# A decoder's ramps and ends reworked: first norm, cell, wide block and experts

## The chip, the cores and the metric

One core of one Trainium2 chip runs the whole program. The metric is the device time of one execution in microseconds (us); lower is better. Inputs and weights start in DRAM and the result goes back to DRAM.

## The reference, cut to what matters

Sixteen sequences of 64 rows with 128 features pass through two decoder layers. In outline, with `ln` a LayerNorm and `rms` its form without the mean:

```
# layer 0
y = x + attn(ln(x) * g_attn + b_attn)          # causal, 16 heads of 8; attn's output is also ctx
xs = ln(y) * g1 + b1; vs = 0
for _ in range(8):                             # "the cell"
    u  = tanh(ctx @ w_ctx + xs @ w_x + b_inl)
    vs = vs + 0.1 * (u - xs - vs)
    xs = xs + 0.1 * vs
y = y + xs; y = y + gelu_mlp(ln(y) * g2 + b2)
x = ln(x + y);  x = ln(x + local_attention(x, ctx_1024))
x = ln(x + ternary_conv_ffn(x))                # quantized rows and weights
# layer 1
x = ln(x + wide_attention(x))                  # 16 heads of 64: "the wide block"
x = ln(x + cross_attention(x, ctx_1024))       # the second block of attention
h = x + causal_attention(rms(x) * g1)          # "the third block": positions turned by cos and sin
f = rms(h) * g2
p = softmax(f @ w_router)                      # 8 experts; the two largest shares kept and scaled to sum 1
y = h + sum_e share_e * (silu(f @ wg[e]) * (f @ wu[e])) @ wd[e]
out = ln(x + y)
```

Everything is computed in fp32 or in forms that keep its precision. In the wide block and the experts each fp32 operand is split into a high and a low part, and a product is three TensorE matmuls of those parts.

## The kernel before, in words

The 1024 rows lie in 8 tiles of 128 (NT = 8); a half is 4 tiles (TH = 4) or 512 columns. There are two layouts: rows in `X`, `R`, `A`, and features (rows turned by TensorE) in `XT`. Each engine has its own instruction stream, written out by hand in the functions below, with semaphores between them; nothing reorders it, so the order inside each engine's function is the order of the work. A `joined_stages` group is one block in which several stages follow without a barrier; between blocks all engines meet, and the semaphores are cleared.

`load_inputs` (line 143) starts the loads on the queues of SyncE and ScalarE, sets constants on GpSimd, and, when all small loads are in, copies `identb` and `causal` to bf16 on GpSimd (lines 204 to 207) and turns the parameter rows on TensorE (line 226). `norm` (line 235) computes statistics and the variance on VectorE, the power -1/2 on GpSimd (line 316), applies it on VectorE (line 285), turns the tiles on TensorE (line 330) and stores features by ScalarE (line 342). With `spare` given TensorE first runs six bf16 matmuls whose result is unused (line 324).

`attend` is an attention over 8 tiles. Its last part projects, adds, takes statistics by groups of tiles (lines 725, 730), applies (line 754) and turns into features (line 971, ScalarE 649). `warm` is a number of unused matmuls ahead of that turn. `inner_steps` is the cell (line 1010 on): TensorE multiplies by `wx` (1006, 1012), ScalarE takes tanh (1045) and writes `pull` to PSUM (1039), VectorE makes `move` and `lag` (1087, 1094), GpSimd adds to the state (1071). Both halves alternate.

`wide_attention` starts with the projection of queries and keys from `XH` and `XL`, which the norm ahead of it writes.

`experts` has 16 units: expert e and half of the columns, u = 2e + half. On TensorE `up(u)` is three times (c = 0, 1, 2) a gate and a lift product, 6 matmuls a c (lines 1487 to 1489); `down(u)` is 9 matmuls into bank 6 + half. Between them ScalarE takes silu (2034), VectorE multiplies (2074), ScalarE writes the high part `PH` (2040), VectorE the low part `PL` (2078). `scale` (2088) multiplies by the routing share, GpSimd's `gather` (1949) adds to `acc`. TensorE waits in `up(u)` for silu and low of the unit before, and `down(u)` for `scale(u - 2)`. The routing runs beside: products with `wrout` (1992), softmax and the two largest (2116 to 2123), their indices (2125), the shares (2126 to 2134), a turn (1999), a ScalarE copy (2054), a store to DRAM and a load of each expert's row spread over the partitions (1923). At the end TensorE turns `acc` and the last `part` and sums them in one bank by products with the identity (2009, 2017), VectorE adds them to the residue (2148), and a `norm` with `out` follows.

## Time and profile before

| what | value |
|---|---|
| median of 3 runs | 481.37 us (480.1 to 481.93) |
| profiled execution | 482.41 us, its span 480.6 us |
| TensorE matmul (PE) busy | 412.3 us, 86% of the span |
| VectorE (DVE) busy | 340.5 us, 71% |
| ScalarE (ACT) busy | 292.8 us, 61% |
| GpSimd (POOL) busy | 187.6 us, 39% |
| mean granted TensorE clock | 0.959 |

The span runs from the first to the last instruction. Busy shares of a pipelined engine say how long something was in it, not that it ran at its peak. A row of the timeline gives start, duration (of a merged run with its count), engine, line, operation and in brackets the idle time before it and who ended it. PEld is TensorE's weight load, which overlaps its matmuls; a name with q (SPq, POOLq) is the engine's sequencer.

### The profile page before, as it was taken

To read this page: it belongs to the slowest core of one execution; us is meant where nothing else is said; L and a number is where in the kernel's file an instruction comes from. 1 tells how busy PE (TensorE), PEld (TensorE's weight loads), DVE (VectorE), ACT (ScalarE), POOL (GpSimd) and SP (SyncE) were. 2 spreads that over 40 slices of the span, in tenths; PEclk is the share of its full clock that TensorE was granted. 3 is DMA by queue.
4 is the path that set the end of the run, shared out by engine and by line. 5 is a ranking of instruction groups with operands and counts; after the bars stand their busy time and mean duration, and the time that the engine had idled before them with its cause. 6 is when DMAs were issued, how large, how long until landed. Compare 5 with 4: busy or idle time off the path is not lost. (4 is left out here: it accounts for less than half of the span.)

```text
span 480.6 us, 10798 instructions
## 1 busy us (share of the span) xinstructions
PE 412.3 (86%) x4186; PEld 284.6 (59%) x4186; DVE 340.5 (71%) x744; ACT 292.8 (61%) x542; POOL 187.6 (39%) x152
## 2 busy tenths in 40 slices
PE   2999789988956677989997879899969999999991
PEld 1556325464643454767776536646658788888880
DVE  3478598756986984556537659887868877777755
ACT  1688587637846663786765369548844666666630
POOL 5653195344411801363602174256221023444411
PEclk9999999999997887999999999999977999999997
DMA  3741000000000001200000000000003232221101
GB/s 93 199 131 27 0 0 3 0 2 1 1 3 0 0 1 24 56 3 19 23 1 9 3 0 3 1 1 2 3 3 98 90 94 94 94 93 44 45 1 44
DMA packets 23373, 15.74 MB, mean 33 GB/s; under 512 B 9541, under 2 KB 22042, under 8 KB 23322
## 3 DMA queue, kind: packets, MB, share of 16 engines
q1 hardware_dynamic: 22488, 14.69, 10.6%
q8 instruction: 33, 0.54, 0.5%
q10 hardware_dynamic: 834, 0.37, 0.3%
q14 instruction: 18, 0.15, 0.1%
HBM read 14.49 MB, written 0.56 MB: 31 GB/s over the span
## 5 line engine op out<-in xcount | busy, mean ns | idle before, releaser
L364 POOL TENSOR_TENSOR Kx<-KT,head_of 128x1024 f32<-128x1024 f32 x32 | 60.4, 1897 | 42.0 <-PE psum L814 27.6
L685 DVE TENSOR_REDUCE mx<-psum 128x16 f32<-128x1024 f32 x32 | 39.1, 1223 | 23.8 <-PE psum L814 23.8
L2074 DVE TENSOR_TENSOR psum<-psum,sg 128x512 f32<-128x512 f32 x48 | 33.4, 700 | 21.7 <-PE psum L1489 13.8
L2034 ACT ACTIVATE sg<-psum 128x512 f32<-128x512 f32 x48 | 28.6, 596 | 23.3 <-PE psum L1489 23.2
L580 ACT ACTIVATE Pr<-Pr 128x512 f32<-128x512 f32 x64 | 36.8, 624 | 6.1 <-DVE Pr L694 4.6
L1487 PE MATMUL psum<-XH,WH 128*128 128x512 f32 x96 | 38.9, 405 | 0.5 <-DVE PL L2078 0.5
L1489 PE MATMUL psum<-XH,WL 128*128 128x512 f32 x96 | 38.4, 400 | 0.0
L1488 PE MATMUL psum<-XL,WH 128*128 128x512 f32 x96 | 38.4, 400 | 0.0
L814 PE MATMUL psum<-Kx,QT 64*64 64x512 f32 x256 | 36.2, 640 | 0.9 <-ACT QT L346 0.9
L594 ACT ACTIVATE PT<-psum 128x512 f32<-128x512 f32 x64 | 34.7, 595 | 1.8 <-PE psum L838 0.4
L838 PE MATMUL psum<-identf,Pr 128*128 128x128 f32 x256 | 33.9, 275 | 1.9 <-ACT Pr L580 1.2
L1942 POOL TENSOR_TENSOR WL<-We,WH 128x1152 fp32r<-128x1152 f32 x6 | 16.1, 2682 | 48.3 <-ACT WH L2046 48.3
L2040 ACT ACTIVATE PH<-psum 128x512 fp32r<-128x512 f32 x48 | 28.5, 595 | 10.3 <-DVE psum L2074 10.3
L2078 DVE TENSOR_TENSOR PL<-psum,PH 128x512 fp32r<-128x512 f32 x48 | 32.9, 685 | 1.3
L316 POOL TENSOR_TENSOR nrstd<-nvar,minus_half 128x4 f32<-128x4 f32 x12 | 12.2, 1021 | 50.4 <-DVE nvar L280 50.0
L838 PEld LDWEIGHTS psum<-identf,Pr 128*128 128x128 f32 x256 | 28.5, 141 | 3.6 <-ACT Pr L580 3.0
L1821 DVE TENSOR_REDUCE mx<-psum 128x16 f32<-128x1024 f32 x8 | 9.8, 1225 | 29.3 <-PE psum L1655 29.3
L856 PEld LDWEIGHTS psum<-PT,Vx 128*32 128x32 f32 x1024 | 15.8, 109 | 23.9 <-issue 12.1
L694 DVE TENSOR_TENSOR Pr<-psum,mx 128x1024 f32<-128x1024 f32 x24 | 29.4, 1224 | 0.8
L562 POOL TENSOR_TENSOR rstd<-var,minus_half 128x4 f32<-128x4 f32 (+1 forms) x8 | 9.4, 1176 | 51.6 <-DVE var L748 25.4
L856 PE MATMUL psum<-PT,Vx 128*32 128x64 f32 x1024 | 20.9, 222 | 2.3 <-ACT PT L594 2.3
L1949 POOL TENSOR_TENSOR acc<-acc,part 128x512 f32<-128x512 f32 x12 | 15.5, 1295 | 17.8 <-DVE part L2088 17.8
(336 smaller groups left out, 1052.2 us busy)
## 6 DMA issues: line engine op xcount, KB each, us to landing
weight<-routing_rows SPq DMA_DIRECT2D x8, 512.0 KB, 4.3
We<-in_L_ffn_wg_dram SPq DMA_DIRECT2D x8, 192.0 KB, 2.5
We<-in_L_ffn_wu_dram SPq DMA_DIRECT2D x8, 192.0 KB, 2.6
We<-in_L_ffn_wd_dram SPq DMA_DIRECT2D x8, 192.0 KB, 3.9
QKr<-in_L_attn_w_qkv_dram SPq DMA_DIRECT2D x32, 32.0 KB, 1.9
ffw<-in_L_attn_ff_w_dram SPq DMA_DIRECT2D x2, 256.0 KB, 3.1
C<-in_ctx_dram SPq DMA_DIRECT2D x1, 512.0 KB, 4.7
bw<-in_L_ffn_w_dram SPq DMA_DIRECT2D x2, 256.0 KB, 3.9
```

Of the source, the lines that this page charges most:

```text
L364: return pool.tensor_tensor(ch["Kx"][:, t % 2, :, :], ch["KT"][:, tile_cols(t)].unsqueeze(1).to_broadcast([P, 8, P]), ch["head_of"][:, :]. ...
L580: act.activation(Pr[:, s, 8 * m:8 * m + 8, :], Pr[:, s, 8 * m:8 * m + 8, :], ACT.Exp, scale=-scale if zero_keys else scale).then_inc(exp_d ...
L594: act.activation(PT[:, s, 4 * m:4 * m + 4, :].rearrange("p h q -> p (h q)"), psum[:, 4 + m, :], ACT.Copy).then_inc(turned_kept, 1)
L685: dve.tensor_reduce(mx[:, s, :], scores_of(s), AX, ALU.max).then_inc(max_done, 1)
L814: mm = pe.matmul(psum[keys, 2 * s + r, :], QT[feats, tile_cols(2 * t + b, S)], Kx[feats, s, :, keys], start=not causal, stop=True)
L838: mm = pe.transpose(psum[:, 4 + m, i * P:(i + 1) * P], Pr[:, s, h:h + 2, :].rearrange("p h k -> p (h k)"), ch["identf"][:, :])
L856: mm = pe.matmul(psum[32 * g:32 * g + 32, 6 + s, at:at + 64], Vx[:, 2 * t + b, 4 * i + g, :], PT[:, s, 4 * i + g, 64 * b:64 * b + 64], sta ...
L1487: pe.matmul(out, lhs_high, rhs_high, start=start, stop=False)
L1488: pe.matmul(out, lhs_high, rhs_low, start=False, stop=False)
L1489: return pe.matmul(out, lhs_low, rhs_high, start=False, stop=stop)
L2074: dve.tensor_tensor(psum[:, HC + c, :], psum[:, HC + c, :], sg[:, c, :], ALU.mult).then_inc(prod_done, 1)
L2078: dve.tensor_tensor(PL[:, u % 2, c, :], psum[:, HC + c, :], PH[:, u % 2, c, :].bitcast(F32), ALU.subtract)\
```

## The change

Edits, in the order of the program:

- `load_inputs`: GpSimd's two copies become a function that the first norm calls behind its powers; TensorE runs three matmuls over `Vx` once GpSimd has set it, before it waits for the loads. The first norm has no fillers of its own.
- `inner_steps`: the first `lag` comes from VectorE, and no `pull` is written ahead of step 1; step 1 uses `lag` for both.
- The norm ahead of the wide block: five fillers behind the transposes (`fill=5`), and the Exp table asked for at its start (`table`).
- The third block: eight fillers (`warm=8`), ScalarE asks for the Silu table, and high and low parts `XH`, `XL` are made straight from PSUM (`parts`), before `XT`.
- `experts` joins the third block's group. The routing products stand behind the first c of unit 0; the routing's operations on ScalarE and VectorE are spread over units 0 to 2; the turn of the shares stands in unit 2, and scale(0), scale(1), scale(2) stand later. The sum of rows on GpSimd moves to units 8 and 9.
- The end of `experts`: the sum is turned by transposes of both halves and added on VectorE, `turn_last(0)` stands inside the last `down`, and the last norm is written out in `experts`, half by half.

```diff
@@ load_inputs @@
-            pool.wait_ge(loaded, all_loaded)
-            pool.tensor_copy(ch["identb"][:, :], ch["identf"][:, :]).then_inc(small_done, 1)
-            pool.tensor_copy(ch["causal"][:, :], ch["causalf"][:, :]).then_inc(small_done, 1)
-            pool.wait_ge(small_done, 9)
...
         def _(pe):
+            pe.wait_ge(small_done, 7)
+            ones = ch["Vx"][:, :, :, :].rearrange("p b h e -> p (b h e)")
+            for _n in range(3):
+                pe.matmul(psum[:, 4, :], ones[:, 0:P], ones[:, 0:512], start=True, stop=True)
             pe.wait_ge(loaded, all_loaded)
...
-            pe.wait_ge(small_done, 9)
-            pe.wait_ge(kept, 1)
...
@@ norm @@
+            if behind is not None:
+                behind[0](pool)
...
+                for _n in range(fill):
+                    pe.matmul(psum[:, spare, :], ch["identb"][:, :],
+                              ch["causal"][:, :].unsqueeze(1).to_broadcast([P, 8, S]), start=True, stop=True)
+                if behind is not None:
+                    behind[1](pe)
...
+                if table is not None:
+                    act.activation(ch["pad"][:, 0, 0:1], ch["unround"][:, :], table).then_inc(table_set, 1)
@@ attend @@
+            if parts is not None:
+                act.activation(ch["pad"][:, 0, 0:1], ch["unround"][:, :], ACT.Silu).then_inc(silu_ready, 1)
+                for half in range(2):
+                    act.wait_ge(x_turned, half + 1)
+                    act.activation(parts[0][:, cols(half)], psum[:, 4 + half, :], ACT.Copy, scale=par[:, gain:gain + 1])\
+                        .then_inc(x_high, 1)
...
+                    dve.scalar_tensor_tensor(out=parts[1][:, cols(half)], in0=psum[:, 4 + half, :], scalar=par[:, gain:gain + 1],
+                                             in1=parts[0][:, cols(half)].bitcast(F32), op0=ALU.mult, op1=ALU.subtract)\
+                        .then_inc(x_low, 1)
@@ inner_steps @@
-            for h in range(2):
-                act.activation(lag[:, h, :], half_of(xs, h), ACT.Copy, scale=-dt * dt).then_inc(lag_set[h], 1)
-                pulled(h, 0)
...
-                                         in1=pull[:, h, :], op0=ALU.mult, op1=ALU.add)\
+                                         in1=lag[:, h, :] if i == 1 else pull[:, h, :], op0=ALU.mult, op1=ALU.add)\
...
+            for h in range(2):
+                half_ready(dve, x_ready, h)
+                dve.tensor_scalar(lag[:, h, :], half_of(xs, h), -dt * dt, None, ALU.mult).then_inc(lag_set[h], 1)
@@ experts, TensorE @@
+                    if u == 0 and c == 0:
+                        route()
+                    if u == 2 and c == 1:
+                        turn_routing()
...
                 for c in range(HC):
+                    if u == UNITS - 1 and c == 1:
+                        turn_last(0)
...
+            def turn_sum():
+                for half in range(2):
+                    pe.wait_ge(summed, UNITS - 5 + half)
+                    pe.wait_ge(silu_done, HC * UNITS - 2 + half)
+                    for i in range(TH):
+                        mm = pe.transpose(psum[:, half, i * P:(i + 1) * P], acc[:, tile_cols(half * TH + i)], ch["identf"][:, :])
+                    mm.then_inc(acc_turned, 1)
...
             for u in range(2, UNITS):
                 up(u)
                 if u == 2:
                     pe.wait_ge(comb_kept, 1)
                 down(u - 1)
...
-            pe.wait_ge(silu_done, HC * UNITS)
-            turn_sum(0)
-            turn_last(0)
-            turn_sum(1)
+            turn_sum()
             down(UNITS - 1)
             turn_last(1)
@@ experts, ScalarE @@
                 high(u, 0)
-                if u == 1:
+                silu(u, 2)
+                if u == 0:
+                    exponentials()
+                high(u, 1)
+                if u == 2:
                     keep_routing()
-                silu(u, 2)
-                high(u, 1)
                 high(u, 2)
@@ experts, VectorE @@
+            for u in range(UNITS):
+                multiply(u, 0)
+                multiply(u, 1)
+                low(u, 0)
+                if u == 0:
+                    shifted_logits()
+                elif u == 1:
+                    share()
+                multiply(u, 2)
+                if u == 3:
+                    scale(0)
+                low(u, 1)
+                if u == 1:
+                    combine()
+                low(u, 2)
+                if u == 0:
+                    two_largest()
+                elif u == 3:
+                    scale(1)
+                elif u >= 4:
+                    if u == 4:
+                        scale(2)
                     scale(u - 1)
...
+            add_rows(0, acc_turned, 0)
+            add_rows(1, acc_turned, 0)
+            add_rows(0, turned, 1)
+            statistics(0)
             scale(UNITS - 1)
+            variance(0)
+            add_rows(1, turned, 1)
+            statistics(1)
+            variance(1)
+            apply(0)
+            apply(1)
@@ decoder @@
-            norm(nc, ch, R, X, XH, after=rows, spare=0, low=XL)
+            norm(nc, ch, R, X, XH, after=rows, spare=0, low=XL, fill=5, table=ACT.Exp)
...
-        with joined_stages(nc, ch):
-            rows = experts(nc, ch, ins["L1_ffn_wg"], ins["L1_ffn_wu"], ins["L1_ffn_wd"], R, X)
-            norm(nc, ch, R, X, out=out, after=rows)
+            experts(nc, ch, ins["L1_ffn_wg"], ins["L1_ffn_wu"], ins["L1_ffn_wd"], R, X, out, feat, low)
```

`shifted_logits`, `two_largest`, `share` and `combine` hold the routing's VectorE operations of before: the maximum and shift; sum, inverse, product, MAX8 and indices of the eight tiles; the indices as fp32, the sum of the two largest, its inverse and the two comparisons; the products, their sum and the shares.

## Rows read from the trace of the kernel before

**Rows 1.** The page: the chain that ended last by line, and the granted clock in 40 slices.

```profile
PE psum L1487 7%; PE psum L1488 7%; PE psum L1489 7%; PE psum L1992 1%; PE psum L2017 0%; PE psum L2009 0%; DVE psum L2074 0%; DVE PL L2078 0%; ACT PH L2040 0%; DVE X L285 0%; DVE at L2125 0%; POOLq L96 0%; POOL nrstd L316 0%; DVE nstats L274 0%; DVE part L2088 0%
...
PEclk9999999999997887999999999999977999999997
```

**Rows 2.** Timeline of the start: start us, us, engine, line, operation, out<-in, count.

```profile
4.42 0.67 POOL L201 MEMSET Vx<- 64x128 f32 x2
...
7.12 0.17 DVE L280 TENSOR_SCALAR nvar<-nmv 128x4 f32<-128x4 f32 x1
...
9.39 1.99 POOL L316 TENSOR_TENSOR nrstd<-nvar,minus_half 128x4 f32<-128x4 f32 x2 [0.33 <-POOL causal L206]
...
9.41 2.74 PE L324 MATMUL psum<-causal,identb 128*128 128x512 bf16 x6 [0.61 <-POOL causal L206]
...
13.04 1.63 ACT L342 ACTIVATE XT<-psum,params 128x512 f32<-128x512 f32 x2 [4.01 <-PE psum L330]
```

**Rows 3.** Timeline where the cell begins.

```profile
55.52 1.98 PE L1006 MATMUL psum<-XT,wx 128*128 128x512 f32 x4 [0.26 <-ACT XT L649]
...
58.43 1.22 ACT L1045 ACTIVATE psum<-psum,params 128x512 f32<-128x512 f32 x2
...
59.10 0.69 DVE L1087 SCALAR_TENSOR_TENSOR move<-psum,lag 128x512 f32<-128x512 f32 x1 [4.23 <-ACT psum L1045]
...
59.87 6.57 POOL L1071 TENSOR_TENSOR XT<-XT,move 128x512 f32<-128x512 f32 x5 [6.15 <-DVE move L1087]
```

**Rows 4.** Lines 2100 and 1953 alone: ns min/median/max, first and last start.

```profile
L2100 DVE TENSOR_TENSOR XL<-XT,XH x2: 1166/1460/1755, 359.9 to 361.0; 128x512 fp32r<-128x512 f32 x2
...
L1953 POOL TENSOR_TENSOR R<-R,X x2: 1274/1494/1715, 359.2 to 360.5; 128x512 f32<-128x512 f32 x2
```

**Rows 5.** Timeline where the wide block begins.

```profile
187.39 0.77 PE L1487 MATMUL psum<-XH,QKh 128*128 128x512 f32 x1 [1.88 <-PEq L96]
...
191.75 0.39 PE L1488 MATMUL psum<-XL,QKh 128*128 128x512 f32 x1
```

**Rows 6.** Timeline from the third block's end into the experts.

```profile
355.72 2.32 PE L971 MATMUL psum<-identf,A 128*128 128x128 f32 x8 [1.58 <-DVE A L754]
...
359.24 3.56 PE L1992 MATMUL psum<-wrout,XT 128*128 128x8 f32 x16 [1.20 <-PEq L96]
...
362.65 0.77 PE L1487 MATMUL psum<-XH,WH 128*128 128x512 f32 x1
...
363.62 1.28 ACT L2034 ACT_TABLE_LOAD   x1
...
364.46 0.65 DVE L2123 MAX8 top<-prob 128x8 f32<-128x8 f32 x8
```

**Rows 7.** Windows: us, busy (x) of PE, PEld, DVE, ACT, POOL, granted clock, DMA.

```profile
355.00:356.00 1.00, 0.28 (x2) 0.27 (x2) 0.93 (x8) 0.00 (x0) 0.46 (x1) 0.76 0.00 0
...
365.00:366.00 1.00, 1.00 (x4) 0.77 (x3) 0.41 (x3) 0.51 (x1) 0.00 (x0) 0.62 0.16 49
```

**Rows 8.** The chain of waits in order of time, one piece of it.

```profile
370.67 1.11 DVE at L2125 x8
```

**Rows 9.** Timeline of the routing's last operation, and of the experts' fourth unit.

```profile
373.78 0.29 DVE L2134 TENSOR_TENSOR comb<-pick,total 128x64 f32<-128x64 f32 x1
...
381.77 0.40 PE L1487 MATMUL psum<-XH,WH 128*128 128x512 f32 x1
```

**Rows 10.** The page's DMA issues: KB each, us from issue to landing.

```profile
weight<-routing_rows SPq DMA_DIRECT2D x8, 512.0 KB, 4.3
```

**Rows 11.** Timeline of the end.

```profile
463.67 1.05 PE L2009 MATMUL psum<-identf,acc 128*128 128x128 f32 x8
...
466.65 0.48 PE L1487 MATMUL psum<-PH,WH 128*128 128x512 f32 x1
...
469.79 1.16 PE L2017 MATMUL psum<-identf,part 128*128 128x128 f32 x8 [0.78 <-DVE part L2088]
...
474.44 2.36 DVE L285 TENSOR_SCALAR X<-R,nmv,nrstd 128x128 f32<-128x128 f32 x8
```

More of the change, by code:

```diff
@@ L1868, in _, with experts @@
             dve.wait_ge(added, 2)
-def experts(nc, ch, wg, wu, wd, rest, add):
+def experts(nc, ch, wg, wu, wd, rest, add, out, feat, low_ready, eps=1e-5):
     psum, XT, comb = ch["psum"], ch["XT"], ch["comb"]
@@ L1935, in _ @@
                 load_weight(e)
+            rows = out.rearrange("(t b) s d -> (b s) t d", b=2)
+            for half in range(2):
+                sp.wait_ge(normed, TH * (half + 1))
+                sp.dma_start(rows[:, half * TH:(half + 1) * TH, :], ch["X"][:, half * TH:(half + 1) * TH, :]).then_inc(stored, 16)
+            sp.wait_ge(stored, 32)
         @block.gpsimd
@@ L1949, in gather @@
                 pool.tensor_tensor(acc[:, cols(half)], acc[:, cols(half)], part[:, half, :], ALU.add).then_inc(summed, 1)
-            for half in range(2):
-                tiles = slice(half * TH, (half + 1) * TH)
-                pool.tensor_tensor(rest[:, tiles, :], rest[:, tiles, :], add[:, tiles, :], ALU.add).then_inc(rest_done, 1)
             split(2)
@@ L1958, in _ @@
                 gather(u)
-            pool.wait_ge(summed, UNITS - 4)
+                if u in (8, 9):
+                    tiles = slice((u - 8) * TH, (u - 7) * TH)
+                    pool.tensor_tensor(rest[:, tiles, :], rest[:, tiles, :], add[:, tiles, :], ALU.add).then_inc(rest_done, 1)
+            for half in range(2):
+                tiles = slice(half * TH, (half + 1) * TH)
+                pool.wait_ge(var_done, half + 1)
+                pool.tensor_tensor(rstd[:, tiles], var[:, tiles], ch["minus_half"][:, tiles], ALU.pow).then_inc(root_done, 1)
         @block.tensor
@@ L1989, in down, with turn_last @@
                 mm.then_inc(down_done, 1)
-            for t in range(NT):
-                mm = pe.matmul(psum[:, 7, t * NE:(t + 1) * NE], XT[:, tile_cols(t)], ch["wrout"][:, :], start=True,
-                               stop=True)
-            mm.then_inc(logits_done, 1)
+            def turn_sum():
+                for half in range(2):
+                    pe.wait_ge(summed, UNITS - 5 + half)
[3 more added lines that the diff above has]
+                    mm.then_inc(acc_turned, 1)
+            def turn_last(half):
+                pe.wait_ge(scaled, UNITS - 1 + half)
+                pe.wait_ge(added, half + 1)
+                for i in range(TH):
+                    mm = pe.transpose(psum[:, half, i * P:(i + 1) * P], part[:, half, i * P:(i + 1) * P], ch["identf"][:, :])
+                mm.then_inc(turned, 1)
             up(0)
@@ L2046, in weights_high, with exponentials @@
                 act.activation(WH[:, s, :], W[:, s, :], ACT.Copy).then_inc(w_high, 1)
-            for half in range(2):
-                act.activation(XH[:, cols(half)], XT[:, cols(half)], ACT.Copy).then_inc(x_high, 1)
-            act.wait_ge(chain, 2)
-            act.activation(prob[:, :, :], prob[:, :, :], ACT.Exp).then_inc(exp_done, 1)
+            def exponentials():
+                act.wait_ge(chain, 2)
+                act.activation(prob[:, :, :], prob[:, :, :], ACT.Exp).then_inc(exp_done, 1)
             def keep_routing():
@@ new lines, in combine @@
+            def combine():
+                own(*[dve.tensor_tensor(pick[:, k, :, :], pick[:, k, :, :], wide(top[:, :, k]), ALU.mult) for k in range(2)])
+                own(dve.tensor_tensor(pick[:, 0, :, :], pick[:, 0, :, :], pick[:, 1, :, :], ALU.add))
+                dve.tensor_tensor(comb[:, :, :].rearrange("p e t -> p t e"), pick[:, 0, :, :], wide(total[:, :]), ALU.mult)\
+                    .then_inc(comb_done, 1)
+            for u in range(UNITS):
[20 more added lines that the diff above has]
+                        scale(2)
@@ L2149, in add_rest, with statistics, variance @@
                                   ALU.add).then_inc(added, 1)
-            add_rest(0)
-            scale(UNITS - 1)
-            add_rest(1)
-            dve.wait_ge(added, 2)
-    return added, 1, 0
+            def statistics(half):
+                dve.wait_ge(added, 3 + half)
+                for t in range(half * TH, (half + 1) * TH):
+                    dve.bn_stats(stats[:, t, :], rest[:, t, :]).then_inc(stats_done, 1)
+            def variance(half):
+                tiles = range(half * TH, (half + 1) * TH)
+                part_of = slice(half * TH, (half + 1) * TH)
+                for t in tiles:
+                    dve.wait_ge(stats_done, t + 1)
+                    dve.bn_aggr(mv[:, t, :], stats[:, t, :]).then_inc(agg_done, 1)
+                dve.wait_ge(agg_done, TH * (half + 1))
+                dve.tensor_scalar(var[:, part_of], mv[:, part_of, 1], eps, None, ALU.add).then_inc(var_done, 1)
```

160 lines of the change are left out of this document (77 added, 83 removed).

## The prediction

> **What bounds the kernel now.** I read the page first: the chain that ended last names, after its many small pieces, only TensorE lines 1487 to 1489 with 7% each, and the granted clock is below full only in slices 12 to 15 and 29 and 30 [rows 1]. The three lines are the split products of the experts, and the reader is to see that the last quarter of the kernel is TensorE work at full clock, while before it one engine hands to the next. So an edit pays there only if it starts that run earlier, keeps it free of holes, or shortens what follows it. I then read the timelines at the five places that the change touches: start [rows 2], cell [rows 3, 4], wide block [rows 5], entry of the experts [rows 6 to 10] and end [rows 11]. The profiled execution took 482.41 us for a span of 480.6; the median of the runs shown, 481.37, is 1.04 below it. I sum against 482.41 and take the same difference off the median.
>
> **First norm: 2.0 us gained (1.0 to 2.6).** Now GpSimd makes its two powers at 9.39, behind the copies that need all loads, though the variances are there at 7.29 [rows 2]. TensorE runs six fillers in 2.74 us from 9.41, and the first features leave ScalarE's queue at 13.04. In the new order the powers run at about 6.1 and 7.4, one us each, and the normalised rows are done by 9.4. The bound becomes TensorE: three ones products, two instructions each, start when GpSimd's last set ends, 4.42 + 0.67 = 5.1. Such a 512-column fp32 instruction takes 0.43 at full clock (four in 1.98 [rows 3]), and I double it: TensorE is cold here, the page's clock notwithstanding, since six bf16 fillers in 2.74 are 0.43 each, as the 512-column products at half clock [rows 5]. Six times 0.85 gives 10.2; with the clock back for the last one, 9.8. Parameter turn 0.2, four transposes and landing 0.8 to 1.0, and the features start at 10.9 to 11.3: 2.0 sooner. If half clock lasts through the transposes it is 1.0 to 1.5; at full clock the loads (8.5) would bound and give up to 2.6. All behind is a chain and shifts along. The copies run in GpSimd's free time before it spreads keys.
>
> **Cell: 1.3 us gained (0.4 to 1.9).** Two of the four products are in at 56.5, yet the first tanh starts at 58.43, behind four ScalarE copies [rows 3]. Two of these go to VectorE (free then), two vanish: tanh at 56.6, 1.85 sooner. From there VectorE sets the pace, 1.33 a half step, GpSimd's 6.57 / 5 = 1.31 beside it. Against it: the first lag update now reads both inputs from SBUF instead of one from PSUM. The one place where VectorE has two SBUF inputs while GpSimd works takes 1.17 and 1.76 us for 512 columns, where the neighbours with one PSUM input take 0.69, and GpSimd's second add is stretched from 1.27 to 1.72 [rows 3, 4]: the two take turns. Here the first update starts 0.04 ahead of GpSimd and wins, the second waits for GpSimd's add: 0.55 lost, which leaves 1.3. At worst both wait (0.4 left), at best none.
> The Trainium skill ("SBUF — State Buffer", on the shared port pair) calls it an exclusive lock held for a whole instruction; by that rule the loss is up to a full 1.3 us add, by the rows 0.5 to 1.1.
>
> **Wide block: 0.6 us gained (0.8 lost to 1.8 gained).** Its first ten products run at 0.43 each, 187.39 to 191.75, instead of 0.23 [rows 5]; TensorE had sat idle for 1.88 us before. Five fillers behind the transposes close that hole. At half clock they take 5 x 0.43 from about 185.3 and hold the barrier, 0.7 late; if the clock then returns near 189.1, the eleventh product is 0.6 sooner. If it returns no sooner, 0.7 or 0.8 is lost; if it never drops, 1.8 is gained. The Exp table moves to where ScalarE is idle, hidden.
>
> **Experts' entry: 0.4 us lost (2.5 lost to 1.0 gained).** This is the part that I work out longest, for it looks like the gain and isn't. Removed: a barrier, two splits of XT, the eight-transposes' half clock (2.32 us for eight [rows 6]; the clock falls in 355 to 356 and is back in 365 to 366 [rows 7]), and 3.56 us of routing products ahead of the first expert product at 362.65. With eight fillers behind the projection (8 x 0.21, half of the cold 0.43, is 1.7, done at 355.9, when the first row is ready) the clock holds. Half 0 is turned at 356.7, its high part done at 357.4, its low part at 358.15: products start at 358.2, 4.4 us sooner, at 0.233.
> Then the chain of routing. TensorE, ScalarE (0.5 to 0.6 a tile) and VectorE (0.6 to 0.7) in their new orders:
> - Products of c 0, 16 routing products at full clock (1.75), logits read at 361.7. VectorE multiplies c 1 first (363.1), then shifts the logits (364.8); ScalarE's table goes to Exp and back, 1.28 each [rows 6], ending 365.6 and 368.1.
> - VectorE's two_largest starts at 367.6: three small operations 0.75, the eight MAX8 0.65, the index pairs 1.2 [rows 6, 8], so 370.2. TensorE has waited 0.9 for low(0,1).
> - Unit 1: lows at 372.3, 374.3 and 375.8, with share (0.85) and combine (0.95) between them; together these run 371.8 to 374.07 now [rows 8, 9]. TensorE waits 0.3, 0.6 and 0.1. The weights are turned at 375.3.
> - keep_routing now stands behind high(2,1): 378.2, where up(2) has ended at 376.9. TensorE waits 1.5 before down(1).
> - Unit 3: the weight rows land 1.8 + 4.3 us after 378.2 [rows 10], at 384.4; scale(0) stands behind multiply(3,2), which needs the last product of up(3), so it ends at 386.25, and down(2) starts at 386.3, 1.7 late, ending at 388.5.
> Before: up(3) starts at 381.77 [rows 9], and at 0.233 (351 products up to 463.67 [rows 9, 11]) down(2) ends at 388.07. So the 4.4 of head start is spent, with 0.4 more. Afterwards both run without holes. The bounds: half clock for 10 us (2.1 lost more), or VectorE 0.1 faster on each of its steps (1.0 gained).
> A rule that speaks against the change: the Trainium skill ("ScalarE: Activation LUTs", What ACT_TABLE_LOAD costs) gives each switch a drain on top of the load, 2.66 us in all. The row shows the load at 363.62, right behind Exp, and nothing like that behind it. By the page two_largest would start some 1.4 later, and the sum would be 1.4 us higher.
>
> **End: 3.4 us gained (2.8 to 3.8).** Before the last down, TensorE now turns both halves of the sum as identity products, eight in 1.05, waits for part and turns it: down(15) starts at 466.65, 2.98 behind 463.67 [rows 11]. New: eight transposes, 1.1, and down(15) at 464.75. The last half-0 turn (0.55) sits inside it, by then ready (its wait on the added sum ends 465.2). Last product 467.2 instead of 468.6; scale(15) ends 468.5; turn_last(1) costs 0.7 instead of 1.16 [rows 11], so the last add ends 469.95 instead of 471.7. Behind it stood both halves' statistics, two powers and eight applies to 476.80; half 0's are now done in VectorE's waits, leaving half 1's statistics 0.9, variance 0.5, power 1.1 and four applies 0.9: 473.4. Uncovered (half 0's statistics late) this costs 0.6. The rows' add on GpSimd, moved from the entry into units 8 and 9, has idle time there.
>
> **Sum.** 2.0 + 1.3 + 0.6 - 0.4 + 3.4 = 6.9: 482.41 becomes 475.5, the median 481.37 becomes 474.5.
>
> **Rivals.**
> - *The entry's chain is longer* (table drains, or the clock falls in its holes of 1.5 us): 3 more, 477.5. For it: clock lost at 355 after a gap of that size [rows 6, 7]. Against: it stays full through the cell's stop and go [rows 1, 3].
> - *The fillers do all they can*: wide 1.8, cell 1.9, start 2.6, so 2.4 more, 472.1. Against: half clock reached the wide block's transposes already.
> - *The change doesn't do what it says*: the ramps give their lower bounds, 1.0, 0.4, -0.8, the entry -2.5, the end 2.8: 0.9 gained, 480.5, no change.
> - *Slower*: the clock, lost once at the entry, isn't given back while TensorE keeps stopping. Then the 99 products up to down(2)'s end cost 0.193 more each, 19.1, less the 5.2 of waits that they fill: 13.9 more, 488.4. It decides against the change from half of that on, some 50 products. For it: the clock was away for ten us here [rows 7], though with TensorE busy for most. Against: no slice but two dips is low [rows 1].
>
> **How the numbers follow.** Forecast 0.60, longer chain 0.16, best fillers 0.13, no effect 0.06, slower 0.05. The range, 471.5 to 478.5, takes in the first three and leaves out the last two and some of the tails. A measurement of this kernel tells about 0.5%, 2.4 us, from no change: faster 0.89, same 0.06, slower 0.05.
>
> **What would show it.** First features at 11.1; first tanh 1.85 nearer to its products, one lag update of some 1.2 us; the wide block's first products partly at 0.23; first expert product some 4.4 us earlier relative to the third block, then waits of TensorE on low(0,1), on comb_kept (1.5) and on scale(0) (1.7); down(15) 1.1 behind the sum's turn; some 3.5 us from last add to last apply. I am wrong if the entry gains two us or more, if the wide block starts late and at half clock, or if the lag updates wait every time.

## The result, and the profile after

The changed kernel takes **473.53 us** (median of 4 runs, 472.46 to 475.56) beside 480.92 us of the kernel before: ratio 0.9846, 95% interval 0.9816 to 0.9875, so 7.4 us gained (6.0 to 8.8). Run again later beside other kernels it took 474.14 (6 runs) against 481.2: 0.9838 (0.9795 to 0.9881). Forecast were 474.5 us and a range of 471.5 to 478.5. The profiled execution took 473.13 us, span 471.2, so the two profiles differ by 9.3 us, more than the medians do. Where those 9.3 come from, and which of them were the change's, is the subject of what follows.

The page after, at the two places of [rows 1] (chain by line, and granted clock in 40 slices):

```profile
PE psum L1516 6%; PE psum L1518 6%; PE psum L1517 6%; PE psum L848 2%; DVE mx L713 2%; DVE Pr L722 2%; PE psum L872 1%; PE psum L890 1%; PE psum L944 1%; PE psum L840 1%; PE psum L945 1%; DVE PL L2129 1%; ACT Vx L451 1%; DVE psum L2125 0%; PE psum L856 0%
...
PEclk9999999999997789999999999999999999999996
```

The dip in slices 29 and 30, the entry of the experts, is gone. Slices 12 to 14, the quantised block, stay low; slice 15, where the wide block begins, reads 9 in place of 7.

**Start, cell and wide block.** The timeline after, beside [rows 2, 3 and 5] (start us, us, engine, line, operation, count, and in brackets the idle time before it):

```profile
5.14 5.29 PE L223 MATMUL psum<-Vx 128*128 128x512 f32 x6 [5.14 <-POOL Vx L201]
...
10.53 1.09 PE L341 MATMUL psum<-identf,R 128*128 128x128 f32 x8
...
11.23 1.44 ACT L360 ACTIVATE XT<-psum,params 128x512 f32<-128x512 f32 x2 [0.40 <-PE psum L341]
...
53.56 1.98 PE L1040 MATMUL psum<-XT,wx 128*128 128x512 f32 x4 [0.27 <-ACT XT L677]
...
54.73 0.66 ACT L1078 ACTIVATE psum<-psum,params 128x512 f32<-128x512 f32 x1 [0.55 <-PE psum L1040]
...
56.15 0.69 DVE L1120 SCALAR_TENSOR_TENSOR lag<-move,lag 128x512 f32<-128x512 f32 x1
...
57.47 1.04 DVE L1120 SCALAR_TENSOR_TENSOR lag<-move,lag 128x512 f32<-128x512 f32 x1
...
179.75 2.35 PE L341 MATMUL psum<-identf,X 128*128 128x128 f32 x8 [1.09 <-DVE X L294]
181.93 1.24 PE L344 MATMUL psum<-causal,identb 128*128 128x512 bf16 x5
183.99 0.47 PE L1516 MATMUL psum<-XH,QKh 128*128 128x512 f32 x1 [0.81 <-PEq L96]
184.30 0.39 PE L1517 MATMUL psum<-XL,QKh 128*128 128x512 f32 x1
...
189.78 1.23 DVE L1849 TENSOR_REDUCE mx<-psum 128x16 f32<-128x1024 f32 x1 [6.33 <-PE psum L1684]
```

The six instructions of the ones products take 0.88 each, as at half clock, and the features leave at 11.23. The first tanh starts at 54.73 where it started at 58.43; it stands 1.16 behind the start of its products in place of 2.91, so 1.75 of this belongs to the cell. The five fillers ahead of the wide block take 1.24 together, 0.25 each: that is full clock (2.4 GHz), not the half that the prediction gave them, and the ten products behind them start 0.22 to 0.39 apart from the first on, most of them 0.23, where they started some 0.43 apart before.

**Entry.** First expert product, routing products, ScalarE's tables:

```profile
352.11 0.50 PE L1516 MATMUL psum<-XH,WH 128*128 128x512 f32 x1 [0.35 <-DVE XL L811]
...
353.62 1.85 PE L2033 MATMUL psum<-wrout,XT 128*128 128x8 f32 x16
...
358.32 1.28 ACT L2099 ACT_TABLE_LOAD   x1
359.61 0.26 ACT L2099 ACTIVATE prob<-prob 128x64 f32<-128x64 f32 x1
...
360.86 1.28 ACT L2083 ACT_TABLE_LOAD   x1
362.15 1.08 ACT L2083 ACTIVATE sg<-psum 128x512 f32<-128x512 f32 x2
```

and TensorE's waits between 350 and 395 us (for whom, us in total, times, longest):

```profile
PE psum L1516 <- DVE acc L2139: 1.5, 1, 1.5
PE psum L1516 <- ACT comb_rows L2103: 1.2, 1, 1.2
PE psum L1516 <- DVE PL L2129: 1.0, 2, 0.7
```

Here the reader is to see the head start being spent: three kinds of waits, 3.7 us, each behind an instruction of the routing that another engine has in its queue. The sixteen routing products (1.85) lie between the first expert product and down(2) now as well, and stood ahead of both before.

**End**, beside [rows 11]:

```profile
457.90 1.04 PE L2055 MATMUL psum<-identf,acc 128*128 128x128 f32 x8
458.69 0.48 PE L1516 MATMUL psum<-PH,WH 128*128 128x512 f32 x1
...
462.44 0.66 PE L2062 MATMUL psum<-identf,part 128*128 128x128 f32 x4 [0.87 <-DVE part L2139]
...
463.14 0.69 DVE L2209 TENSOR_TENSOR R<-psum,R 128x512 f32<-128x512 f32 x1 [0.26 <-PE psum L2062]
...
465.12 2.36 DVE L2229 TENSOR_SCALAR X<-R,mv,rstd 128x128 f32<-128x128 f32 x8
```

The last add of the kernel before, for comparison:

```profile
470.99 0.69 DVE L2148 TENSOR_TENSOR R<-psum,R 128x512 f32<-128x512 f32 x1 [1.25 <-PE psum L2017]
```

Between two fixed points in each stage, one profile against the other (us, before then after, gained):

| stretch | before | after | gained | forecast |
|---|---|---|---|---|
| start to VectorE's first reduce | 19.23 | 17.28 | 1.95 | 2.0 |
| to the MLP behind the cell | 67.58 | 66.21 | 1.37 | 1.3 |
| to the turn ahead of the wide block | 96.21 | 96.26 | -0.05 | 0 |
| to the wide block's first reduce | 11.89 | 10.03 | 1.86 | 0.6 |
| to its last reduce | 59.08 | 58.65 | 0.43 | 0 |
| to the apply behind it | 20.17 | 19.63 | 0.54 | 0 |
| to the third block's apply | 81.22 | 81.23 | -0.01 | 0 |
| to down(2) | 30.59 | 30.87 | -0.28 | -0.4 |
| to down(14) | 75.60 | 75.63 | -0.03 | 0 |
| to the end of the last apply | 15.23 | 11.69 | 3.54 | 3.4 |

Four of the five terms stand in this pair of profiles. The wide block gained 1.9 at its ramp in place of 0.6, and another 1.0 inside.

### The profile page after: what moved, and what is told of

Its sections match the earlier page's. It is cut to its first block and busy times, and to the rows that moved or that the text cites. A ratio compares the mean times of both kernels' runs of the same rounds, so it can differ in the third digit from the quotient of the medians.

```text
span 471.2 us, 10783 instructions
## 1 busy us (share of the span) xinstructions
PE 410.1 (87%) x4183; PEld 279.1 (59%) x4183; DVE 340.2 (72%) x748; ACT 293.6 (62%) x541; POOL 187.9 (40%) x152
## 5 line engine op out<-in xcount | busy, mean ns | idle before, releaser
L848 PE MATMUL psum<-Kx,QT 64*64 64x512 f32 x256 | 34.6, 614 | 0.9 <-ACT QT L364 0.9
L1849 DVE TENSOR_REDUCE mx<-psum 128x16 f32<-128x1024 f32 x8 | 9.8, 1225 | 27.4 <-PE psum L1684 27.4
L325 POOL TENSOR_TENSOR nrstd<-nvar,minus_half 128x4 f32<-128x4 f32 x10 | 10.2, 1021 | 38.7 <-DVE nvar L289 38.7
```

The lines of the kernel that those rows point to most:

```text
L848: mm = pe.matmul(psum[keys, 2 * s + r, :], QT[feats, tile_cols(2 * t + b, S)], Kx[feats, s, :, keys], start=not causal, stop=True)
```

## The experiments

**The wide block's fillers, taken away and put alone.** `wide_nofill` edits one argument of the changed kernel:

```
-            norm(nc, ch, R, X, XH, after=rows, spare=0, low=XL, fill=5, table=ACT.Exp)
+            norm(nc, ch, R, X, XH, after=rows, spare=0, low=XL, fill=0, table=ACT.Exp)
```

> The changed kernel with no filler products behind the transposes ahead of the wide block; ScalarE's early table stays. Theory A (the five fillers alone keep TensorE's clock full over the wide block's ramp, and that is worth 1.75 us there; the other 0.95 us that the wide block lost inside came from elsewhere): the first ten products of the block take some 0.43 us each instead of 0.23, the first reduce of VectorE in the block comes 1.7 to 1.9 us later counted from the first product of before the ramp, and the kernel takes 475.3 us where the changed one takes 473.5. Theory B (the fillers also bring the 0.95 us inside the block): 476.2 us. Rival (the clock would have stayed without them, since the stages ahead changed): full clock all the same, 473.5 us or less.

`before_wide` puts `fill=5, table=ACT.Exp` and their code into the kernel before, and takes the Exp preload out of the wide block.

> The kernel before with only the wide block's part of the change: five fillers behind the transposes and the Exp table loaded in the norm. Theory A: the wide block's first products run at 0.23 us, its first VectorE reduce comes 1.75 us sooner than in the kernel before, and the kernel takes 479.2 us against 480.9. Theory B (also 0.95 us inside the block): 478.2 us. My prediction's own term (half clock through the fillers, 0.6 us): 480.3 us. Rival (the gain needs the earlier parts of the change): 480.9 us.

Measured: `wide_nofill` 475.2 us, ratio to before 0.9859 (0.9819 to 0.9899); `before_wide` 480.68 against 481.17, ratio 0.9994 (0.9968 to 1.002). By the stretch from the turn to the first reduce: 11.38 us without fillers in the changed kernel, 10.03 with them in the kernel before. The first reduce and the first product of `wide_nofill`:

```profile
184.35 0.57 PE L1516 MATMUL psum<-XH,QKh 128*128 128x512 f32 x1 [1.89 <-PEq L96]
...
191.48 1.23 DVE L1849 TENSOR_REDUCE mx<-psum 128x16 f32<-128x1024 f32 x1 [7.67 <-PE psum L1684]
```

The turns ahead of them, of the kernel before and then of `wide_nofill`:

```profile
183.02 1.10 PE L330 MATMUL psum<-identf,X 128*128 128x128 f32 x4 [1.09 <-DVE X L285]
184.27 1.25 PE L330 MATMUL psum<-identf,X 128*128 128x128 f32 x4 [0.15 <-DVE X L285]
```

```profile
180.10 1.09 PE L341 MATMUL psum<-identf,X 128*128 128x128 f32 x4 [1.10 <-DVE X L294]
181.35 1.10 PE L341 MATMUL psum<-identf,X 128*128 128x128 f32 x4 [0.15 <-DVE X L294]
```

So the fillers do close the hole, in both kernels; the rivals, that the clock would stay anyway or that the earlier edits are needed, fall. Their size has to be read from profiles in like state. In the kernel before the clock had fallen during the turns already (1.25 for the second four, 2.50 for all eight); in `wide_nofill`, `before_wide` and the changed kernel these took 2.35. With the turns at full clock the fillers give 11.38 less 10.03, 1.35 us. The other 0.5 of the 1.86 comes of the clock's having fallen ahead of where the fillers stand: ten products of the kernel before start some 0.43 apart, eight of `wide_nofill`. The fillers can't have had a part in that. But the time of `before_wide` shows 0.5 us of it, and its interval ends at 1.5. Its profile lost 0.9 us in the cell, where the granted clock fell (0.62 in 60 to 64 us), and 0.9 at the entry, where nothing was changed. By its time the gain of this part alone stays unsettled; by the stage it is there. What else moves between runs of one program had to be found before sizes of 1 us could be told.

**What moves from one execution to the next.** I took the same fixed points in all 14 profiles. Three places account for most of it:

- *The fillers' own clock.* In 8 of the 12 profiles with fillers ahead of the wide block the five took 1.24 us, and the stretch to the first reduce 10.03 to 10.10. In the other 4 they took 2.34, half clock (1.2 GHz) as I had forecast, and the stretch 10.75 to 11.02; in these the eight turns ahead took 2.41 to 2.50, as in the kernel before, whose stretch was 11.89. Like with like, the fillers give 1.3 where the turns are at full clock, and 0.9 to 1.1 where they are not. One of those 4 (`ramps2`), timeline:

```profile
180.83 2.34 PE L344 MATMUL psum<-causal,identb 128*128 128x512 bf16 x5
183.47 0.47 PE L1517 MATMUL psum<-XH,QKh 128*128 128x512 f32 x1 [0.30 <-PEq L96]
...
189.29 1.23 DVE L1850 TENSOR_REDUCE mx<-psum 128x16 f32<-128x1024 f32 x1 [6.90 <-PE psum L1685]
```

- *The hole behind the wide block.* TensorE waits 1.41 us there for the next stage. The four products behind it ran at full clock in the changed kernel's profile and at half in 6 of the 11 profiles without fillers at this place, 1.65 us lost each time. The changed kernel, then `entry_old`, same code here:

```profile
265.55 1.96 PE L425 MATMUL psum<-CT,yw 128*128 128x512 f32 x4 [1.41 <-PEq L80]
```

```profile
266.49 3.60 PE L425 MATMUL psum<-CT,yw 128*128 128x512 f32 x4 [1.41 <-PEq L80]
```

- *Inside the wide block*, 58.45 to 59.97 us from first to last reduce, whatever the kernel.

The kernel before had lost 1.65 us more in its profile (clock 0.79 in 104 to 108 us), as none of the others did. The changed kernel's profile in turn has 10.25 us from the first turn of rounded rows to the last ternary product in the quantised block, where the two kernels of before's code have 8.98 and 8.77; in the 12 profiles of it and its variants that is 10.25 to 10.32 ten times and 8.97 twice. These two cancel in the line of -0.05 above. It is the clock again: in the ten it stood at half for 3.4 us of this stretch, in the other four for 0.3 to 1.4. That the changed kernel really loses 1.3 us there more often is what 10 of 12 against 0 of 2 suggests; it isn't shown.

**Fillers behind the wide block.** `exit_fill` adds, behind the transposes that end `wide_attention`:

```
+            for _n in range(5):
+                pe.matmul(psum[:, 3, :], ch["identb"][:, :], ch["causal"][:, :].unsqueeze(1).to_broadcast([P, 8, S]),
+                          start=True, stop=True)
```

> The changed kernel with five fillers more, behind the transposes that end the wide block (before and after alike have a hole of 1.4 us there; the four products behind it took 1.96 us in the profile of the changed kernel, and 3.60 at half clock in that of the same code with the old routing). Theory (whether the clock falls in that hole differs from one execution to the next and is a main part of the scatter of 3 us between runs): 1.96 us in every profile, highest run some 1.6 us nearer to the lowest, median 0.8 us lower, 472.7 us. Rival (the scatter comes from elsewhere): the runs spread over 3 us as before, 473.5 us.

Measured: 473.06 us (472.06 to 474.25), ratio 0.9823 (0.9796 to 0.985); 1.1 below the changed kernel's later 474.14, whose six runs spread over 3.9 us. The two are from different comparisons, and their ratios, 0.9823 and 0.9838, differ by less than their intervals. In its profile, and in those of the two later kernels with these fillers, the four products took 1.95 or 1.96: 3 of 3, against 5 of 11 without. Here is `keep_exit`:

```profile
263.85 1.24 PE L1779 MATMUL psum<-causal,identb 128*128 128x512 bf16 x5
265.42 1.95 PE L425 MATMUL psum<-CT,yw 128*128 128x512 f32 x4 [0.33 <-PEq L80]
```

The hole is 0.33 now. Three of three could still be luck (5/11 cubed is 9%), so the direction is well supported and the size, 0.8 on average, is not measured by itself.

**The inside of the wide block.** In the first ten profiles its length followed the start of GpSimd's split of head 6 closely (27.75 us plus that), a split that waits for a load which SyncE issues behind an output load. `qk_early` issues QK loads first:

```
-            load_qk(4)
-            for j in range(5, NP1):
-                load_qk(j)
-                load_out(j - 1)
-            load_out(NP1 - 1)
+            for j in range(4, NP1):
+                load_qk(j)
+            for j in range(4, NP1):
+                load_out(j)
```

> The changed kernel with SyncE's loads inside the wide block in another order: all QK weights first, then all output weights, so that the load of head 6 no longer stands behind the output load that waits for GpSimd's split. Theory (in ten profiles the time from the block's first VectorE reduce to its last is 27.75 us plus the time until GpSimd's split of head 6 starts, which waits for this load; 30.86 to 32.18 us, whatever the kernel): GpSimd's wait for that transfer of 4.4 to 5.3 us goes, TensorE becomes the bound, and first to last reduce takes 58.3 us or less instead of 58.65 to 59.97; 473.0 us at most. Rival (the load's landing only goes along with something else that delays the block, TensorE or ScalarE): the split starts earlier, and first to last reduce still takes 58.7 to 60 us; 473.5 us.

Measured: 473.56 us (470.7 to 475.47), ratio 0.9809 (0.9749 to 0.9869). The wait for the transfer went, the split started 27.4 us behind the first reduce instead of 30.9, and first to last reduce took 58.88, no less than in the changed kernel's profile. The theory falls: load and length had a common cause. What the profiles show instead are pauses of TensorE in which it waits for nothing that is recorded ("issue"), ahead of the transposes of `Pr` and of the small 64x64 products. The changed kernel (block of 58.65 us) and `wide_nofill` (59.97), 188 to 262 us:

```profile
PE psum L1697 <- issue: 1.8, 2, 1.3
PE psum L1712 <- issue: 0.7, 1, 0.7
```

```profile
PE psum L1697 <- issue: 2.1, 2, 1.6
PE psum L1712 <- issue: 1.8, 3, 0.9
```

Over all profiles these pauses go from 2.4 to 3.9 us and the length from 58.45 to 59.97, roughly together (one with 3.2 had 58.65). The traces tell one thing more. The page counts 33 transfers of instructions on queue q8, 16 KB each. Each of the 24 pauses ahead of the small products (0.26 to 1.15 us, in 13 of the 14 profiles) ended 1.2 to 1.5 us behind the end of such a transfer. That TensorE waited for its own instructions there is a likely cause, argued from this coincidence; no run tests it. The pauses ahead of the turns of `Pr`, 1.8 us in ten of the profiles, don't follow it and stay open. None of the change's edits lies here.

**The end.** `old_tail` is the changed kernel with the identity products, single adds and separate last norm of before.

> The changed kernel with the end of the kernel before: the sum turned as identity products in two halves with the last scaled half between, one add for each half, and the last norm as a stage of its own behind it. The rows' add on GpSimd stays in units 8 and 9. Theory (the tail is worth 3.5 us by itself, all in what stands behind down(14)): from the end of down(14) to the last apply 15.2 us instead of 11.7, and 477.0 us against 473.5. Rival (part of it comes from the joined stages or the moved add): 474.5 to 476 us.

Measured 477.51 us, ratio 0.9913 (0.9885 to 0.994). From down(14) to the last apply 15.19 us, against 11.69 in the changed kernel, and 15.23 and 15.21 in the two of before's code: 3.5 us, all in the tail, by a term that repeats to 0.04.

**The entry: old order, no warm fillers, two steps moved.** `entry_old` keeps join, parts and warm fillers, and has the routing where it was (products ahead of `up(0)`, Exp and the two largest ahead of unit 0, turn behind `down(0)`, `keep_routing` in unit 1, scalings behind whole units).

> The changed kernel with the routing in its former order: the 16 routing products ahead of the first expert product, Exp and the two largest ahead of VectorE's first unit, the turn behind down(0), keep_routing in unit 1, the scalings behind whole units, and the last preload of ScalarE's tables set to Exp. Join, parts, warm fillers and tail stay. Theory (the reworked order of the routing spends the head start of 4.4 us, in waits of TensorE of 1.0, 1.2 and 1.5 us): first expert product some 3 us later than in the changed kernel (355.3 us), from there to down(2) 23.3 us as in the kernel before, so down(2) at 378.6 instead of 380.2 and 472.0 us in all. Rival (any order waits for the same chain of logits, two largest and weight rows): down(2) at 380 to 382, 473.5 to 475 us, TensorE waiting 3 us or more in units 1 to 3.

Measured 472.96 us, ratio 0.9823 (0.9792 to 0.9854). First expert product 5.67 us behind the third block's apply, against 2.82; down(2) 28.73 behind it, against 30.87, with no wait of TensorE on the routing's results: 2.1 us better than the changed kernel, although the clock fell to 0.51 in 360 to 362 us. So the new order of the routing cost more than the earlier start of the products was worth, and the entry gained, where it did, by the join and the parts.

`warm0` sets `warm=8` to 0 in the third block.

> The changed kernel without the eight fillers behind the third block's projection. Theory (they keep the clock through the entry): the granted clock falls to 0.5 ahead of the eight transposes, these take 1.9 us for eight or more in place of 1.7 with the wait, the first expert products run at 0.43 us for some 8 us, and down(2) starts 33 us behind the block's first apply instead of 30.9: 475.6 us. Rival (the reordered entry has no hole long enough for the clock to fall, so that they are not needed): full clock, 473.5 us.

Measured 477.67 us (10 runs, 474.45 to 480.99), ratio 0.992 (0.988 to 0.996), 2 us above the expectation. The four slowest runs (479.6 to 481.0) had a mean granted clock of 0.953 or 0.954, the other six 0.957 to 0.973. Windows of the profile, from a run of 477.68 (us, TensorE busy and count, granted clock, DMA share and GB/s):

```profile
350.00:352.00 2.00, 0.49 (x2) 0.96 0.03 8
352.00:354.00 2.00, 1.58 (x6) 0.50 0.00 0
354.00:356.00 2.00, 1.64 (x6) 0.50 0.00 0
356.00:358.00 2.00, 2.00 (x7) 0.50 0.00 0
358.00:360.00 2.00, 2.00 (x16) 0.83 0.00 0
```

down(2) is 32.73 behind the apply, 1.9 later than with the fillers (expected 2.1). By its stage, the change's eight fillers do what the prediction gave them. TensorE had been idle for 1.58 us ahead of the turn when the clock fell. Why the median is higher than this profile's stages explain was not followed up; the slow runs spent more time at half clock, and where was not profiled.

`entry_keep` moves two steps of the changed kernel:

```
                 silu(u, 1)
+                if u == 2:
+                    keep_routing()
                 high(u, 0)
...
                 high(u, 1)
-                if u == 2:
-                    keep_routing()
...
-                multiply(u, 2)
                 if u == 3:
                     scale(0)
+                multiply(u, 2)
```

> The changed kernel with two steps of the routing moved: ScalarE keeps the turned weights ahead of high(2,0) instead of behind high(2,1), and VectorE scales unit 0 ahead of multiply(3,2) instead of behind it. Theory (the head start of the entry is spent by where these two steps stand, not by the length of the chain): TensorE's wait of 1.18 us ahead of down(1) goes, the weight rows land some 2.2 us sooner, the wait of 1.54 us ahead of down(2) goes, and down(2) starts 28.2 us behind the third block's first apply instead of 30.9; 470.9 us where the changed kernel takes 473.5. Rival (the chain of Exp, two largest, indices, turn and two DMAs sets the time whatever the place of its steps): only the first wait goes and comes back ahead of down(2), 30.5 us or more, 473.2 us.

Measured 471.56 us, ratio 0.9788 (0.976 to 0.9815). TensorE's waits between 353 and 395 us:

```profile
PE psum L1516 <- DVE PL L2129: 1.0, 2, 0.7
PE psum L1516 <- DVE acc L2139: 0.7, 1, 0.7
```

The wait on `comb_rows` is gone and the one on `scale(0)` is 0.7 instead of 1.5; down(2) comes 28.60 behind the apply, 2.27 sooner. The place of two instructions in two queues held the head start, not the length of the chain.

**Start and cell.** `ramps2` changes `range(3)` to `range(2)` for the ones products, and has VectorE write the scaled state to PSUM too:

```
                 dve.tensor_scalar(lag[:, h, :], half_of(xs, h), -dt * dt, None, ALU.mult).then_inc(lag_set[h], 1)
+                dve.tensor_scalar(pull[:, h, :], half_of(xs, h), -dt * dt, None, ALU.mult).then_inc(lag_set[h], 1)
...
-                                         in1=lag[:, h, :] if i == 1 else pull[:, h, :], op0=ALU.mult, op1=ALU.add)\
+                                         in1=pull[:, h, :], op0=ALU.mult, op1=ALU.add)\
```

> The changed kernel with two edits in different stages, each read from its own stage. Start: two ones products ahead of the parameters' turn instead of three. Theory: the products end at 8.7 us instead of 10.4, the rows (9.5) become the bound, the first features leave ScalarE 1.1 us sooner. Rival: the clock comes back later with fewer products, and the first scores gain nothing. Cell: VectorE also writes the scaled state to PSUM, and the first lag update reads it there, not twice from SBUF. Theory (VectorE and GpSimd take turns where VectorE reads two tiles of SBUF): the second lag update takes 0.69 us instead of 1.04, the third move comes 0.35 us sooner from the first tanh. Rival (it was GpSimd's add or chance): still 1.0 us. Sum: 472.1 us against 473.5 by the theories, 473.5 by the rivals.

Measured 473.34 us, ratio 0.9828 (0.9796 to 0.986). In their stages both do what the theories said: features at 9.84 instead of 11.23, every lag update 0.69, and 0.35 less from tanh to MLP. In its profile the gain was given back behind them: 0.4 more in the quantised block's turns, 0.7 at the fillers ahead of the wide block (their 2.34 above), 1.0 inside the wide block.

**All together, and the pick.**

> The changed kernel once more, unaltered, beside the next one and with more rounds. What it tells: how far the 7.4 us of the first comparison hold. By the stages of the profiles the change is worth 2.0 (start) + 1.35 (cell) + 1.0 to 1.9 (wide block's ramp) - 0.3 (entry) + 3.5 (end) = 7.6 to 8.5 us, and each profile adds up to 1.65 us lost or not behind the wide block, 0 to 1.3 inside it and up to 1.5 in the block before it, whatever the kernel. So: 473.5 us, 472.3 to 476 by run. Rival (the first comparison was lucky): 475 us.

> The changed kernel with five edits together: two ones products at the start, the lag update's PSUM copy, SyncE's load order in the wide block, five fillers behind it, and the routing's keep and scaling ahead. Theory (each is in a stage of its own, and all stages are one chain): 1.4 + 0.35 + 0.8 + 0.8 + 2.3 = 5.6 us less, 467.9 us. Rival (with an earlier start or fewer products at the start the clock is lost elsewhere, as the edit at the start gained 1.4 us and its kernel only 0.2): 469.5 us or more.

> The changed kernel with the entry's two steps moved and the five fillers behind the wide block, and nothing else: start, cell and load order as in the changed kernel. Theory (what the two edits at start and cell gain, 1.1 + 0.35 us in their own stages, is lost again by clock in the blocks behind: in both kernels with them the quantised block and the wide block's ramp were 1.2 us longer than in the changed kernel's profile): no slower than the kernel with all edits, 471.0 us. Rival (what was lost there was chance): 472.5 us.

Measured on one chip: `after_again` 474.14 us (472.28 to 476.15) and `all_edits` 471.03 (469.4 to 472.11; ratio to before 0.977, 0.9728 to 0.9811), 3.1 above what the sum of its five terms gave. Then `keep_exit`: **470.72 us** (470.09 to 471.75), ratio 0.977 (0.9746 to 0.9795). It has the lowest median here, 3.4 below the changed kernel's later one and 11.3 below the kernel before in its own comparison, with two of the five edits; from `all_edits` it can't be told apart (0.3 us, and the same ratio). The three other edits together bring nothing to the whole that these runs could show: in the two kernels with the shorter start the stretch from MLP to the wide block's first product was 101.7 us, in all other profiles 98.7 to 100.9. By its stages `keep_exit` differs from the changed kernel in one term alone, 2.27 at the entry, and by what the fillers behind the wide block save in other executions.

## Why the prediction was right where it was, and where it was not

- **Start**: forecast 2.0, measured 1.95 in the first pair of profiles, 1.5 to 2.7 against the other profiles of this start; `before_wide`, with the old start, came 0.95 sooner than the kernel before, so 1 us of it is chance too. No run puts the old start or the old cell back alone; these two terms rest on the profiles. The ones products took 5.29 us for six at half clock, where six times 0.85 was given, and bound the start as worked out.
- **Cell**: forecast 1.3, measured 1.37, by the mechanism named: the first lag update ran unhindered (0.69), the second stood against GpSimd's add. It lost 0.35, not 0.55, and `ramps2` shows the cause: with one input in PSUM it takes 0.69 again. GpSimd's first two adds were held up in turn, 1.78 and 1.72 us in the changed kernel and 1.27 each in `ramps2`. Line 1101 alone in the changed kernel, 56 to 58 us (ns min/median/max, first and last start):

```profile
L1101 POOL TENSOR_TENSOR XT<-XT,move x2: 1719/1748/1776, 56.2 to 57.9; 128x512 f32<-128x512 f32 x2
```

The first add ended at 57.97; the second update had started at 57.47 and ended at 58.52, 0.55 behind it. The Trainium skill ("SBUF — State Buffer", shared port pair) speaks of an exclusive lock held for a full instruction, the loser blocked until its end. These rows agree: the update found only the last 0.5 us of the add in its way, so it lost far less than the full add of 1.3 that the prediction gave as the upper end.
- **Wide block: the step that failed.** The mechanism, fillers that close a hole of 1.88 us so that the clock isn't away for the first products, was right; the term was mis-sized. The step said "at half clock they take 5 x 0.43 [...] and hold the barrier". From half clock in the last turns of the profile before I took half clock in the fillers for granted. It holds in 4 of 12 profiles. There the fillers did hold the barrier, but the first product came 0.5 later behind the turns and not 0.7, the products ran 0.23 apart from the second or third on, and the gain is 0.9 to 1.1. In 8 of 12, the changed kernel's among them, the clock was full, and the gain against a profile in the same state is 1.3. The term should have been 0.9 to 1.3 in place of 0.6; the rest of the 1.86 is the clock in the turns ahead, which differs between these two profiles by chance. The other 1.0 us of the wide block in this pair of profiles is none of the change's.
- **Entry**: forecast 0.4 lost, measured 0.28. The sign is not settled: with unchanged code there `before_wide` took 31.46 to down(2), against which the changed kernel's 30.87 is a gain of 0.6. Head start 4.45 (forecast 4.4), wait on `comb_kept` 1.18 (1.5), on `scale(0)` 1.54 (1.7), on low parts 1.0 (1.9). The steps that I feared for unit 1 (0.6 and 0.1) cost 0.31, the one at low(0,1) 0.67 for 0.9. The table loads took 1.28 us and the next activation started 1.29 behind their start. The Trainium skill ("ScalarE: Activation LUTs", What ACT_TABLE_LOAD costs) gives 2.66 us for a switch with its drain; by that the sum would have come out 1.4 us too high, and the rows, which show no drain, decide.
- **End**: forecast 3.4, measured 3.54 and repeated to 0.04 by `old_tail`. down(15) starts 0.79 behind the sum's turn (forecast 1.1). Counted from down(14) the last add ends 2.1 sooner (forecast 1.75), and from there to the last apply it is 3.65 us in place of 5.12, 1.5 sooner (forecast 1.65).
- **No rival came as a whole.** The clock at the entry never fell in the changed kernel, thanks to its fillers, as `warm0` shows. The waits that the slower rival counts as 5.2 add up to 5.1 by the prediction's own list, which changes nothing.
- **The difference between the sum and the medians.** Forecast 6.9. By the terms as measured, with 0.9 to 1.3 for the wide block, 7.5 to 7.9. By the medians 7.1 to 7.4, and by the ratio of the second comparison 7.8 (5.7 to 9.9). So the total is near for no errors that cancel: the one mis-sized term was 0.3 to 0.7 too low. I had taken one profile of each kernel for the kernel. A profile holds up to some 5 us of chance, in either direction: 1.65 behind the wide block, 1.3 in the quantised block, 1.5 inside the wide block, 0.9 at the fillers.

## What to carry to other kernels

An engine's head start is worth what the queues behind it let through: before moving a chain, list for each of its steps what stands ahead of it on its engine, as two moved instructions here gave 2.3 us that the whole reordering had lost. Where two profiles of one pair differ, measure each stage between fixed points and look at the same stage in other profiles of unchanged code before giving the difference to the change. Holes such as these, 1.4 to 1.9 us ahead of dense TensorE work, are worth closing, by their stages, with a few unused matmuls at their front, few enough to end before the barrier at half clock too.

## What was not expected of the hardware

- A hole of 1.41 us in the same code left the granted clock full in 5 profiles and brought it to half in 6, at 1.65 us each; the five fillers ahead of the wide block themselves ran in 1.24 or 2.34 us. The clock at a hole is something to give a chance, not a value.
- Loading a function table cost 1.28 us, with nothing to be seen on top, twice in a row (358.32, 360.86).
- TensorE pauses of 0.3 to 1.6 us, 2.4 to 3.9 us in all over the wide block, come with no wait that the profile names, and sit ahead of runs of small matmuls; 24 of them ended 1.2 to 1.5 us behind a 16 KB transfer of instructions.
- A VectorE operation with both inputs in SBUF beside a running GpSimd add took 1.04 us, and the add 1.78 and the next 1.72; with one of the inputs in PSUM 0.69 and 1.27.
